# Last stage: experts in pairs, column maximum by parts, its spread copy in another bank, the division of spread-back rows on ScalarE

**Profiler page.** The page is one execution under the profiler, slowest core; times in us unless marked ns, Lnnn a source line. Parts: engine busy times, 40 slices in busy tenths (PEclk is TensorE's granted clock), DMA queues, the critical chain, the costliest instruction groups (busy, mean ns, idle before and its releaser), DMA issues. The chain is left out here.

```text
span 3439.7 us, 42670 instructions
## 1 busy us (share of the span) xinstructions
PE 2660.2 (77%) x14988; PEld 1119.6 (33%) x14988; DVE 2417.3 (70%) x4343; ACT 2805.4 (82%) x3164; POOL 2041.5 (59%) x1434
## 2 busy tenths in 40 slices
PE   6777688787887777877877887887887864868776
PEld 3454422222222222222222222222222213757655
DVE  6988677778876767777677777766777725575562
ACT  4665589999999999999999999999999993342441
POOL 4655456767767677776777767766877762021121
PEclk9888799889888989989999888888899876877876
DMA  2364720212005020300502121040100005010100
GB/s 86 110 152 129 169 66 3 55 30 53 14 2 102 5 53 18 66 15 2 101 6 53 25 54 20 2 98 9 34 14 16 4 2 139 25 49 25 50 25 25
DMA packets 143268, 163.85 MB, mean 48 GB/s; under 512 B 49616, under 2 KB 119120, under 8 KB 141008
## 3 DMA queue, kind: packets, MB, share of 16 engines
q1 hardware_dynamic: 143056, 161.13, 20.4%
HBM read 108.53 MB, written 52.56 MB: 47 GB/s over the span
## 5 line engine op out<-in xcount | busy, mean ns | idle before, releaser
L1491 DVE TENSOR_REDUCE b_mxp<-b_side 128x1 f32<-128x512 f32 (+3 forms) x1600 | 908.6, 606 | 392.0 <-PE b_side L1213 239.2
L1365 POOL TENSOR_TENSOR b_EH<-b_A 128x1024 f32<-128x1024 f32 (+3 forms) x320 | 521.3, 1639 | 674.7 <-DVE b_A L1503 674.3
L1298 ACT ACTIVATE b_E<-b_score 128x1024 f32<-128x1024 f32 x960 | 842.7, 902 | 59.8 <-PE b_score L1175 34.2
L1380 POOL TENSOR_TENSOR b_A<-b_A,b_M 128x1024 f32<-128x1024 f32 (+3 forms) x320 | 672.6, 2120 | 15.9 <-ACT b_A L1325 15.9
L1195 PE MATMUL b_out<-b_E,b_V 128*17 128x512 f32 (+3 forms) x3840 | 526.1, 623 | 1.2 <-ACT b_E L1298 1.2
L1503 DVE TENSOR_SCALAR b_A<-b_side 128x512 f32<-128x512 f32 (+1 forms) x640 | 382.7, 632 | 160.6 <-PE b_side L1227 157.4
L1370 POOL TENSOR_TENSOR b_A<-b_A,b_EH 128x1024 f32<-128x1024 f32 (+3 forms) x160 | 389.9, 2457 | 3.1 <-ACT b_EH L1306 3.1
L1464 DVE TENSOR_TENSOR b_A<-b_A,b_EH 128x1024 f32<-128x1024 f32 (+3 forms) x160 | 341.3, 2170 | 21.9 <-ACT b_EH L1306 21.8
L1319 ACT ACTIVATE b_A<-b_A,k_eps_dis,k_root 128x1024 f32<-128x1024 f32 (+1 forms) x320 | 352.9, 1163 | 0.0
L1172 PE MATMUL b_score<-k_QS,k_KS 102*128 102x512 bf16 (+3 forms) x800 | 249.5, 387 | 95.0 <-ACT b_E L1298 83.6
L1313 ACT ACTIVATE b_A<-b_A 128x2048 f32<-128x2048 f32 (+3 forms) x160 | 266.2, 1664 | 11.6 <-POOL b_A L1370 11.4
(11 more groups left out here) (231 smaller groups left out, 4662.6 us busy)
## 6 DMA issues: line engine op xcount, KB each, us to landing
parts<-a_TS SPq DMA_DIRECT2D x32, 768.0 KB
k_QS<-parts SPq DMA_DIRECT2D x132, 128.0 KB
b_M<-m_dram SPq DMA_DIRECT2D x16, 1024.0 KB, 5.2
v_dram<-a_V SPq DMA_DIRECT2D x16, 544.0 KB, 3.0
b_V<-v_dram SPq DMA_DIRECT2D x16, 544.0 KB, 5.1
a_X<-x SPq DMA_DIRECT2D x16, 512.0 KB, 7.1
y_dram<-b_YT SPq DMA_DIRECT2D x64, 128.0 KB, 2.0
c_Y<-y_dram SPq DMA_DIRECT2D x16, 512.0 KB, 6.6
```

The lines of the kernel that those rows point to most:

```text
L1298: a.activation(E[:, n % 2, 2 * half:2 * half + 2, c0:QT], score[half][:, :, c0:QT], ACT.Exp).then_inc(e_ready, 1)
L1365: g_.tensor_tensor(hyp_tile(EH, n, half), x, x, ALU.mult).then_inc(sq_done, 1)
L1380: ins = g_.tensor_tensor(x, x, M[:, hh, c0:QT], ALU.subtract)
L1491: v.tensor_reduce(mxp[:, j * G + h, c:c + 1], src[:, 0:wide], AX_X, ALU.min if g == HYP_G else ALU.max).then_inc(side_free, 1)
```

**Old kernel.**

| What | Value |
|---|---|
| Median of 3 runs | 3440.86 us (3434.36 to 3449.63) |
| Profiled execution, its own time | 3441.52 us |
| Span of the profiled execution | 3439.7 us |
| TensorE matmul (PE) busy | 2660.2 us, 77% |
| VectorE (DVE) busy | 2417.3 us, 70% |
| ScalarE (ACT) busy | 2805.4 us, 82% |
| GpSimd (POOL) busy | 2041.5 us, 59% |
| From 2900 to 3440 us: PE, DVE, ACT, POOL busy | 391.0, 297.5, 209.2, 102.1 us |

**Computes.**

```python
x = x + _layernorm(attention(_layernorm(x)) @ proj_w.T + proj_b)
# _L0_ffn_ref, on _layernorm(x):
xn = _layernorm(x, ln_gamma, ln_beta)
x_unit = _l2norm(xn, axis=-1)
mu_unit = _l2norm(mu, axis=0)
logits = jnp.einsum('bnd,des->bnes', x_unit * scale, mu_unit)
dispatch = jax.nn.softmax(logits, axis=1)
combine = jax.nn.softmax(logits.reshape(B, N, E * S), axis=-1).reshape(B, N, E, S)
slot_in = jnp.einsum('bnd,bnes->besd', xn, dispatch)
h = jax.nn.gelu(jnp.einsum('besd,edh->besh', slot_in, w1) + b1[None, :, None, :], approximate=False)
slot_out = jnp.einsum('besh,ehd->besd', h, w2) + b2[None, :, None, :]
out = jnp.einsum('besd,bnes->bnd', slot_out, combine)
# back outside:
x = x + _layernorm(out)
```

**Modification.**

1. Experts: tiles w1, b1, w2, HT and HG are laid out so that two experts share the 128 partitions. The first product is made for a pair at once; the bias is added for pairs; the gelu is written as two diagonal blocks into HG, which is zero elsewhere. The second product has HG as its weights and w2 as its moving side and leaves slots on the partitions, so that the copy SOT and its turning back are gone.
2. The column maximum is reduced in four parts, one after each group of logits, and then over the parts.
3. The spread copy of the maximum goes to `et_bank[1]`; TensorE's wait for all subtractions is gone, a wait for all ECT copies stands ahead of the spread copy.
4. The division of the spread-back rows moves from VectorE to ScalarE, between the scaling of the next batch's rows, group by group.
5. ScalarE's copies of the next batch's first two groups of turned rows stand ahead of the length's root.
6. At the start of the stage Y is loaded ahead of the projection's weights, and TensorE waits for the weights only from the third tile on.

```diff
--- before.py
+++ after.py
@@ -1576,8 +1576,9 @@
         scale = sb("scale", [P, 1])
         ones = sb("ones", [P, P])
         w1 = sb("w1", [P, 2, E, HID])
-        b1T = sb("b1T", [HID, E])
-        w2 = sb("w2", [HID, E, C])
+        b1T = sb("b1T", [P, E])
+        b1p = sb("b1p", [P, E // 2])
+        w2 = sb("w2", [P, E // 2, C])
         b2r = sb("b2r", [P, 2, C])
 
         Y = sb("Y", [P, NT, C])
@@ -1594,15 +1595,16 @@
         st, st_o = sb("st", [P, 6, NT]), sb("st_o", [P, 6, NT])
         hn = sb("hn", [P, 4, NT])
         nmax = sb("nmax", [P, NT])
+        cpart = sb("cpart", [P, NT // U, SLOTS])
         cmax = sb("cmax", [P, SLOTS])
         cmaxT = sb("cmaxT", [P, 2])
         rz = sb("rz", [P, 2])
         rzo = sb("rzo", [P, NT])
         SI = sb("SI", [P, 2, C])
         SIT = sb("SIT", [P, 2, SLOTS])
-        HT = sb("HT", [HID, SLOTS])
-        HG = sb("HG", [HID, SLOTS])
-        SOT = sb("SOT", [P, 2, SLOTS])
+
+        HT = sb("HT", [P, E // 2, 2 * S])
+        HG = sb("HG", [P, E // 2, 2 * S])
         SO = sb("SO", [P, 2, PAD])
 
         tp_bank = [ps(f"tp{u}") for u in range(2)]
...
@@ -1659,9 +1661,9 @@
                         sp.dma_start(d["out"][b, m * QT:(m + 1) * QT, :].rearrange("(n p) c -> p n c", p=P),
                                      X[:, b % 2, m * U:(m + 1) * U, :]).then_inc(out_stored[b % 2], 16)
 
+                load_y(0)
                 sp.dma_start(wproj[:, :, :], d["wproj"].rearrange("(k p) n -> p k n", p=P)).then_inc(w_first, 16)
                 sp.dma_start(pb[:, :], d["pb"].partition_broadcast(P)).then_inc(w_first, 16)
-                load_y(0)
                 load_x(0)
                 for dst, src in [(mu[:, :, :], d["mu"].rearrange("(k p) e s -> p k (e s)", p=P)),
                                  (gamma[:, :], d["gamma"].partition_broadcast(P)),
@@ -1670,8 +1672,10 @@
                     sp.dma_start(dst, src).then_inc(w_rows, 16)
                 for dst, src in [(w1[:, 0, :, :], d["w1"][:, 0:P, :].rearrange("e p h -> p e h")),
                                  (w1[:, 1, :, :], d["w1"][:, P:C, :].rearrange("e p h -> p e h")),
-                                 (b1T[:, :], d["b1T"]),
-                                 (w2[:, :, :], d["w2"].rearrange("e h c -> h e c"))]:
+                                 (b1T[0:HID, :], d["b1T"]),
+                                 (b1T[HID:P, :], d["b1T"]),
+                                 (w2[0:HID, :, :], d["w2"].rearrange("(i r) h c -> r h i c", r=2)[0]),
+                                 (w2[HID:P, :, :], d["w2"].rearrange("(i r) h c -> r h i c", r=2)[1])]:
                     sp.dma_start(dst, src).then_inc(w_experts, 16)
                 for e in range(E):
                     sp.dma_start(b2r[e % 8 * S:(e % 8 + 1) * S, e // 8, :],
@@ -1696,6 +1700,7 @@
                 g.memset(ones[:, :], 1.0).then_inc(filled, 1)
                 g.memset(XN[:, :, C:CW], 1.0).then_inc(filled, 1)
                 g.memset(SO[:, :, C:CW], 1.0).then_inc(filled, 1)
+                g.memset(HG[:, :, :], 0.0).then_inc(filled, 1)
                 pool.wait_ge(w_rows, 16 * 4)
 
                 def add_beta(b, n):
...
@@ -1815,9 +1820,14 @@
                             dve.wait_ge(l_ready, b * NT + n + 1)
                             v.tensor_reduce(nmax[:, n:n + 1], L[:, n, :], AX_X, ALU.max,
                                             negate=True).then_inc(nmax_ready, 1)
+                        if b:
+                            dve.wait_ge(cmax_ready, b)
+                        v.tensor_reduce(cpart[:, m, :], L[:, m * U:(m + 1) * U, :].rearrange("p n s -> p s n"), AX_X,
+                                        ALU.max).then_inc(cpart_ready, 1)
 
                 def dispatch(b):
-                    v.tensor_reduce(cmax[:, :], L[:, :, :].rearrange("p n s -> p s n"), AX_X,
+                    dve.wait_ge(cpart_ready, (b + 1) * NM)
+                    v.tensor_reduce(cmax[:, :], cpart[:, :, :].rearrange("p m s -> p s m"), AX_X,
                                     ALU.max).then_inc(cmax_ready, 1)
                     dve.wait_ge(cmaxT_psum, b + 1)
                     v.tensor_reduce(cmaxT[:, :], si_bank[0][:, 0:2 * P].rearrange("p (c t) -> p c t", c=2), AX_X,
@@ -1828,7 +1838,7 @@
                         dve.wait_ge(bso_done, b * NT)
                     for m in range(ND):
                         t_ = slice(m * DC, (m + 1) * DC)
-                        v.tensor_tensor(D[:, t_, :], L[:, t_, :], si_bank[1][:, 0:SLOTS].unsqueeze(1).to_broadcast(
+                        v.tensor_tensor(D[:, t_, :], L[:, t_, :], et_bank[1][:, 0:SLOTS].unsqueeze(1).to_broadcast(
                             [P, DC, SLOTS]), ALU.subtract).then_inc(d_sub, 1)
 
                 def slot_inputs(b):
@@ -1845,29 +1855,27 @@
                     v.tensor_copy(SIT[:, :, :].rearrange("p k s -> p (k s)"), et_bank[0][:, :]).then_inc(sit_ready, 1)
 
                 def hidden(b):
-                    dve.wait_ge(w_experts, 16 * (4 + E))
+                    if b == 0:
+                        dve.wait_ge(w_experts, 16 * (6 + E))
+                        pairs = b1T[:, :].rearrange("h (i r) -> h r i", r=2)
+                        for x in range(2):
+                            half = slice(x * HID, (x + 1) * HID)
+                            v.tensor_copy(b1p[half, :], pairs[half, x, :]).then_inc(b1_made, 1)
+                        dve.wait_ge(b1_made, 2)
                     dve.wait_ge(h_psum, b + 1)
-                    v.tensor_tensor(HT[:, :].rearrange("h (e s) -> h e s", s=S),
-                                    et_bank[1][0:HID, 0:SLOTS].rearrange("h (e s) -> h e s", s=S),
-                                    b1T[:, :].unsqueeze(2).to_broadcast([HID, E, S]), ALU.add).then_inc(h_ready, 1)
+                    v.tensor_tensor(HT[:, :, :], et_bank[1][:, 0:SLOTS].rearrange("h (i s) -> h i s", s=2 * S),
+                                    b1p[:, :].unsqueeze(2).to_broadcast([P, E // 2, 2 * S]),
+                                    ALU.add).then_inc(h_ready, 1)
 
                 def slot_outputs(b):
-                    dve.wait_ge(sot_psum, b + 1)
-                    v.tensor_copy(SOT[:, :, :].rearrange("p k s -> p (k s)"), et_bank[0][:, :]).then_inc(sot_ready, 1)
-
-                def slot_outputs_turned(b):
                     dve.wait_ge(so_psum, b + 1)
-                    v.tensor_tensor(SO[:, :, 0:C], et_bank[1][:, :].rearrange("p (c d) -> p c d", c=2), b2r[:, :, :],
+                    v.tensor_tensor(SO[:, :, 0:C], et_bank[0][:, :].rearrange("p (c d) -> p c d", c=2), b2r[:, :, :],
                                     ALU.add).then_inc(so_ready, 1)
 
                 def combine(b, m):
                     for n in range(m * U, m * U + U):
                         dve.wait_ge(fo_psum, b * NT + n + 1)
                         v.reciprocal(rzo[:, n:n + 1], fo_bank[n % U][:, C:CW]).then_inc(fo_step, 1)
-                    for n in range(m * U, m * U + U):
-                        dve.wait_ge(fo_step, b * NT + n + 1)
-                        v.tensor_scalar(D[:, n, :], fo_bank[n % U][:, 0:C], rzo[:, n:n + 1], None,
-                                        ALU.mult).then_inc(fo_ready, 1)
                     for n in range(m * U, m * U + U):
                         dve.wait_ge(fo_ready, b * NT + n + 1)
                         v.bn_stats(stats_o[:, n, :], D[:, n, :]).then_inc(bso_done, 1)
@@ -1925,8 +1933,6 @@
                     slot_outputs(b)
                     if more:
                         residual(b + 1, 2)
-                    slot_outputs_turned(b)
-                    if more:
                         residual(b + 1, 3)
                         second_norm(b + 1)
                     for m in range(NM):
@@ -1973,11 +1979,11 @@
                     a.activation(hn[:, 1, :], hn[:, 0, :], ACT.Sqrt, bias=k["eps_ln"][:, :],
                                  scale=1.0 / C).then_inc(hn_root, 1)
 
-                def rows(b):
+                def rows(b, m):
                     act.wait_ge(hn_step, b * HNS + 5)
                     if b:
                         act.wait_ge(si_psum, b)
-                    for n in range(NT):
+                    for n in range(m * U, m * U + U):
                         a.activation(XN[:, n, 0:C], X[:, b % 2, n, :], ACT.Identity, bias=hn[:, 3, n:n + 1],
                                      scale=hn[:, 2, n:n + 1]).then_inc(xn_a, 1)
 
@@ -2006,6 +2012,12 @@
                         a.copy(ECT[:, :, n * P:(n + 1) * P],
                                et_half[n % U].rearrange("p (c t) -> p c t", c=2)).then_inc(ect_ready, 1)
 
+                def spread_back(b, m):
+                    for n in range(m * U, m * U + U):
+                        act.wait_ge(fo_step, b * NT + n + 1)
+                        a.activation(D[:, n, :], fo_bank[n % U][:, 0:C], ACT.Copy,
+                                     scale=rzo[:, n:n + 1]).then_inc(fo_ready, 1)
+
                 def last_deviation(b):
```

(62 more changed lines are left out.)

**Effect.** Run time went down by 2.5%.

| Kernel | Median, us | Ratio to before, 95% interval | Last stage in the profiled execution, us |
|---|---|---|---|
| before, beside this run | 3442.13 | | 589.0 |
| changed | 3353.72 (3351.46 to 3359.33) | 0.9746 (0.9721 to 0.9771) | 501.7 |

The change takes 88.4 us off the median. The last column counts from the stage's first instruction, a fill of `c_ones` at 2850.7 us before and 2849.9 us after, to the end of the span (3439.7 and 3351.6 us): 87.3 us of the gain lie in the stage that was changed.

What follows compares the result with a forecast made beforehand. In the last stage no engine is full; a chain across TensorE, VectorE and ScalarE sets the end. Savings of 43 + 14 + 15 - 2 = 70 us gave 3371 us, range 3350 to 3394.

Steps and rivals of the forecast that it cites:

- its largest term: Experts, all four batches: 16 records instead of 64 in the second product, no copy or turn back; 43 us saved.
- the new product at 232 ns a record, 3.7 us: Experts' second product in pairs: 16 records of 256 moving columns at 232 ns, 3.7 us instead of 13.8 per batch.
- a term that the prediction called unchanged: Experts' first product: half as many records with twice the weight columns, its 5.4 to 7.0 us taken as unchanged.
- Maximum and its wait: Column maximum and its spread copy: reduction in parts and a shorter wait before TensorE goes on, together 14 us saved.
- the wait for all subtractions: Dispatch: TensorE waits only for the first subtraction and its exp, 2.3 us instead of 4.6; 9 us over four batches.
- Copies of turned rows ahead of the length's root: Next batch's start: VectorE starts 4.3 us and ScalarE up to 7 us earlier; three times 5, 15 us saved.
- Division of the spread-back rows on ScalarE: Spread-back: the ring with the next batch's rows costs 1.5 us three times, the last batch gains 3.5 us.
- take turns on the rows: Spread-back: ScalarE and VectorE alternate in a ring over four rows and the next batch's, 6.2 against 5.8 us.
- the last batch: Spread-back of the last batch, TensorE-bound: moving the division to ScalarE gains 3.5 us.
- Y ahead of the projection's weights: Start of the stage: loading the weights behind Y costs 1 us.
- Its case for a slower kernel: Row alternation far above 6.2 us and paired product at the slower clock with stalls give 3460 us; slower 0.01.
- all 70 us: Whole predicted saving in the last stage: experts 43, maximum 14, next batch's start 15, less 2 for spread-back and weights.

**Why the prediction was right, and why it was too small.**

**The main cause.** The kernel went from 3442.13 to 3353.72 us, and over half of the gain comes from the experts, and there from the second product: 64 fp32 records with 16 moving columns each and 128 weight columns took 13.83 us per batch, 216 ns each; 16 records with 256 moving columns and 32 weight columns take 1.94 us. With the experts alone put back the kernel took 3402.62 instead of 3353.72 us (48.9 us more); with the experts alone changed it took 3394.89 instead of 3442 us (47 us less). The prediction had this as its largest term, fewer records and no copy and turn back, and gave it 43 us; it did not foresee that the new records run four at a time.

**The term that was mis-sized: the new product at 232 ns a record, 3.7 us.** It takes 1.94 us. Two things were missed that pull against each other. The product runs while the granted clock is 0.50, TensorE's 1.2 GHz level, where a record of 256 columns costs 427 ns and not the 232 ns read from a stretch at the high level; that alone would make 6.8 us. But its outputs lie in four different groups of 32 PSUM partitions, and four such records run at once: they start 5 to 8 ns apart, and the next four 427 ns after the first. With all outputs sent to partitions 0 to 31 (most of them overwritten), and nothing else changed, the product took 5.0 to 6.5 us and the kernel 3369.17 us, 15.5 us more. The Trainium skill, "TensorE: Matmul & The Clock Gate", Part 3 (Packing small matmuls), says that products with at most 32 weight columns run concurrently when each writes to its own group of 32 PSUM partitions; the two traces agree, with 1.94 against 5.0 to 6.5 us. By the stretch from the slot inputs to the first reciprocal of the spread-back the experts gave 53.0 us: the 43 predicted, 7.0 from this (4 x (3.7 - 1.94)), and 2.8 from the slot inputs to the bias add, where the first product's 32 records took 6.37 us for 64 records' 6.98, a term that the prediction called unchanged. That the 3.7 us missed by only 1.8 us a batch is luck, as the two errors offset each other: without the overlap the product took 5.0 to 6.5 us.

**Maximum and its wait: 14 us predicted, 20 measured.** With both put back the kernel took 3374.04 us, 20.3 us more. The prediction was right that the reduction (7.1 us whole; 1.98 and 1.96 us now for the last part and over the parts) shows in the first and last batch (3.0 and 3.2 us) and hardly in the middle, where the front of the next batch is as late: in the changed kernel VectorE ends its reduction and then waits 3.84 us in the second batch and 3.89 us in the third for TensorE. The third batch paid 0.3 us. The second paid 2.1 us, but with its second group of logit products at 5.38 instead of 3.69 us, 1.7 us more, and the mean granted clock around that group was 0.72 instead of 1.00. The prediction was short on the wait for all subtractions, 2.3 us a batch: undoing it cost 1.3 to 3.5 us in the stretch up to the slot inputs, 11.4 together.

**Copies of turned rows ahead of the length's root: 15 us predicted, 15.7 measured in the stage.** With them put back behind the root the last stage was 15.7 us longer in the profiled execution and the median 22.5 us higher (3376.25 us); in that execution the other 6.7 us lie ahead of the stage, where the code is the same. The mechanism is the one forecast: VectorE waits 4.39 us for TensorE again, and the first combine exponential comes 5.1 to 6.2 us after the first scaling of logits instead of 2.42.

**Division of the spread-back rows on ScalarE: 1 us lost was predicted, and the sign was wrong.** Back on VectorE it made the kernel 11.2 us slower (3364.88 us), its last stage 14.4 us longer. The prediction had the two engines take turns on the rows, four tiles of one batch and four of the next, and the length of such a turn was foreseen well. The chain of the changed kernel, a middle batch's third group (start us, us, what):

```profile
3131.93 0.22 ACT c_D L2018
3132.30 1.20 ACT c_D L2018 x3
3133.49 1.47 ACT c_XN L1987 x3
3134.99 1.67 DVE c_XN L1789 x2
3136.66 1.32 DVE c_stats L1794 x4
3138.08 0.22 ACT c_D L2018
```

That is 6.15 us per group, against 6.2 forecast and 5.8 before. What the prediction left out is that the last group's statistics no longer stand behind VectorE's 1.56 us of division, so that the stretch from the first reciprocal to the last statistics is no longer than before in the two middle batches (19.4 against 19.6 us), and it undersized the last batch, which gained 5.7 us and not 3.5. TensorE sets the pace there now, 3.46 us per group instead of 4.37. And 6.4 of the 14.4 us lie in the logits of the next batches: with the division on VectorE, TensorE sat idle (8.13 us in the third batch) ahead of the second group of logit products, which then took 6.7 us at a granted clock of 0.54, against 3.69 to 5.38 us. No term of the prediction covered where the clock is low.

**Y ahead of the projection's weights: 1 us lost predicted, 1.5 measured** (72.3 to 73.8 us from the stage's start to the first logits). TensorE began sooner, then waited 5.3 us for the weights and the bias row behind Y. It was not run by itself, but the kernel with the experts alone changed, which has the old order, took 72.5 us there, and the kernels with the new order took 73.8 to 74.8 us.

The prediction (3371 us, range 3350 to 3394) thus held with its direction and range, but its terms together were low by 18 us. The single costs of undoing experts, copies, division and maximum add up to more (50.2 + 15.7 + 14.4 + 19.6 = 99.9 us of stage length) than the 87.3 us gained: the parts aren't wholly independent, and the clock's low stretches fall elsewhere in each kernel, as the 6.4 us of the division show. Its case for a slower kernel was added up wrongly: with all 70 us lost the time is 3441 us, and 3460 us would need 19 us more. Two small slips in its sums change nothing: 10.1 + 0.7 - 0.3 is 10.5 us a batch for the experts and not 10.4, and 3.5, 2 and 9 make 14.5 us for the maximum and not 14.

**What to carry to other kernels.**

A product whose moving side is 16 columns is priced by its weights (at the same low clock a record took 216 ns with 128 weight columns and 109 ns with 64): turn it round so that the wide operand moves, pair small contractions with a block-diagonal operand to fill the 128 rows, and lay outputs of at most 32 weight columns into the four groups of 32 PSUM partitions in turn, so that they overlap. Take the price of a record from a stretch with the granted clock that the place will have, since records of 256 columns came 427 ns apart at one level and 216 ns apart at the other in one product. The same goes for an experiment: look where the low clock fell before you put its whole difference down to the edit. Where engines take turns in a ring, count the whole stretch from first to last and not only the period: work moved away from the last group comes off the end as well.

**What the hardware showed that was not expected.**

- In both kernels one low stretch of TensorE's clock lies on the experts, and it is shorter now. Before, the granted clock was 0.50 through both expert products of the third batch, from 3259.70 to 3281.60, and 0.51 on to 3290.4 us; after, it was 0.56 in the first product and 0.50 in the second, and 0.50 only to 3228.5 us. After those points it stood at 1.00 and 0.99. Ahead of the low stretches TensorE had waited for SI and made a few short transposes. The mean over a middle batch rose from 0.79 and 0.81 to 0.89 and 0.88 though TensorE is busy for 77% of it before and 78% after.
- Other low stretches move with small changes of order. In the changed kernel the second group of logit products took 5.38 us in the third and last batch, where the first group had taken 3.72 us, and 3.69 us in the second batch, where the first group had taken 5.41 us. The mean granted clock was 0.74 from 3149.0 to 3155.5 us in the third batch and 1.00 from 3037.8 to 3047.0 us in the second. Ahead of the second group TensorE had been idle for 3.10 us in the third batch and 2.80 us in the second, and for 8.13 us in the run where it took 6.71 us.
- VectorE's product with gamma, the same instruction before and after, grew from 460 to 654 ns in the mean, 1.41 to about 2.6 us for four, while GpSimd's addition of beta fell from 930 to 877 ns. The rows now reach VectorE one by one from ScalarE, so GpSimd works between and beside its instructions: in one group of four the first two took 0.43 us each and the last two, which began while an addition of GpSimd ran, 0.81 and 0.94 us. Before, VectorE's four came close together and GpSimd's first addition took 1.51 us, the next ones 0.72. The Trainium skill, "SBUF — State Buffer", "SBUF: two separate sides", says that a VectorE operation with two SBUF inputs and a GpSimd operation that reads SBUF exclude each other; these durations would fit that, but no run here isolates it.
- A reduction of 1024 elements per partition over the column-wise view took 1.98 us and of 4096 elements 7.15 us, so four parts and the reduction over them cost 9.9 us of VectorE's time for 7.15. It pays because the earlier parts fit into waits: counted from the first scaling, the last batch's maximum stands after 24.0 us and not after 27.5.
